# Adding the residual by an accumulating DMA in the final pass, and routing the last batch's second half earlier

**Trace summary.** One profiled execution on the slowest core, in us unless ns is written; L12 is line 12 of the kernel. 1 busy time (PEld: TensorE's weight loads), 2 busy tenths in 40 slices (PEclk: granted clock), 3 DMA queues, 4 the chain that ended last, 5 costly groups with the idle time before them and its releaser, 6 DMA issues. The chain is left out here.

```text
span 1255.4 us, 20410 instructions
## 1 busy us (share of the span) xinstructions
PE 1105.5 (88%) x6744; PEld 1004.4 (80%) x6744; DVE 692.2 (55%) x1727; ACT 516.2 (41%) x913; POOL 413.1 (33%) x349
## 2 busy tenths in 40 slices
PE   3576989998989998989999995999999999999760
PEld 2365878887878887878888885999999999997650
DVE  5554764455763555764556641445455454464885
ACT  2323333443333344333344432545446455454543
POOL 3410543010543010444010554334343434113554
PEclk9767999999999999999999997999999999999995
DMA  4683323023323024323025425335244243164773
GB/s 157 230 311 118 115 92 115 1 88 133 110 93 118 2 85 136 106 93 116 7 76 182 131 85 167 75 76 138 40 119 108 51 126 71 26 183 152 243 257 129
DMA packets 85500, 146.30 MB, mean 117 GB/s; under 512 B 10516, under 2 KB 61848, under 8 KB 85408
## 3 DMA queue, kind: packets, MB, share of 16 engines
q1 hardware_dynamic: 69072, 117.69, 28.0%
q0 software_dynamic: 16336, 27.48, 8.7%
HBM read 76.34 MB, written 68.78 MB: 116 GB/s over the span
## 5 line engine op out<-in xcount | busy, mean ns | idle before, releaser
L1504 DVE TENSOR_TENSOR sb_act<-bank,sb_act 128x512 f32<-128x512 f32 (+2 forms) x240 | 148.6, 619 | 420.9 <-PE bank L1023 347.1
L1021 PE MATMUL bank<-sb_h_hi,sb_wup_lo 128*128 128x512 f32 (+2 forms) x960 | 357.1, 372 | 21.2 <-DVE sb_h_lo L1474 13.6
L1023 PE MATMUL bank<-sb_h_hi,sb_wup_hi 128*128 128x512 f32 (+2 forms) x960 | 354.5, 369 | 0.0
L1022 PE MATMUL bank<-sb_h_lo,sb_wup_hi 128*128 128x512 f32 (+2 forms) x960 | 354.0, 369 | 0.0
L948 ACT ACTIVATE sb_act<-bank 128x512 f32<-128x512 f32 (+2 forms) x240 | 129.8, 541 | 448.9 <-PE bank L1023 345.5
L1021 PE MATMUL bank<-sb_wdn_hi,sb_act_lo 128*128 128x256 f32 (+1 forms) x848 | 251.7, 297 | 27.8 <-DVE sb_act_lo L1480 25.8
L1023 PE MATMUL bank<-sb_wdn_hi,sb_act_hi 128*128 128x256 f32 (+1 forms) x848 | 241.1, 284 | 0.0
L1022 PE MATMUL bank<-sb_wdn_lo,sb_act_hi 128*128 128x256 f32 (+1 forms) x848 | 240.4, 283 | 0.0
L1021 PEld LDWEIGHTS bank<-sb_h_hi,sb_wup_lo 128*128 128x128 f32 x960 | 183.7, 191 | 40.1 <-issue 19.3
L1023 PEld LDWEIGHTS bank<-sb_h_hi,sb_wup_hi 128*128 128x128 f32 x960 | 183.6, 191 | 23.3
L1022 PEld LDWEIGHTS bank<-sb_h_lo,sb_wup_hi 128*128 128x128 f32 x960 | 184.1, 192 | 18.2
(11 more groups left out here) (191 smaller groups left out, 1391.8 us busy)
## 6 DMA issues: line engine op xcount, KB each, us to landing
sb_xin<-in_L_ffn_W_dram SPq DMA_DIRECT2D x28, 512.0 KB
sent_scratch<-sb_act SPq DMA_DIRECT2D x8, 1548.0 KB, 20.0
sb_xin<-in_L_attn_x_dram SPq DMA_DIRECT2D x16, 512.0 KB
sb_x<-in_L_attn_x_dram SPq DMA_DIRECT2D x16, 512.0 KB, 3.9
x_scratch<-sb_x SPq DMA_DIRECT2D x16, 512.0 KB, 3.9
hT_scratch<-sb_hr SPq DMA_DIRECT2D x16, 512.0 KB
sb_hfull<-hT_scratch SPq DMA_DIRECT2D x16, 512.0 KB
y_scratch<-sb_ysb SPq DMA_DIRECT2D x14, 512.0 KB, 4.5
```

What stands on the lines that cost most here:

```text
L1021: t_.matmul(o, a_lo, b_hi, start=start, stop=False, skip_group_check=True)
L1022: t_.matmul(o, a_hi, b_lo, start=False, stop=False, skip_group_check=True)
L1023: return t_.matmul(o, a_hi, b_hi, start=False, stop=stop, skip_group_check=True)
L1504: v.tensor_tensor(act[:, m % 2, 0:c.w], bank[(4 if c.wide and m % 2 else 0) + 1][:, 0:c.w], act[:, m % 2, 0:c.w], ALU.mult).then_inc(act_o ...
```

**Old kernel.**

| | before |
|---|---|
| median of three runs | 1248.09 us |
| the profiled execution's own time | 1257.17 us |
| span of its profile | 1255.4 us |
| TensorE busy in the span | 1105.5 us (88%) |
| VectorE / ScalarE / GpSimd busy | 692.2 (55%) / 516.2 (41%) / 413.1 us (33%) |
| an accumulating indirect DMA on GpSimd (L777), 42 of them, mean | 1826 ns |
| an indirect DMA that sends rows (L711), 64 of them, mean | 1099 ns |
| the same kind of bias operation in the attention part (L1354), one at 657.95 us | 0.15 us |
| TensorE busy from 1120 to 1160 us | 37.34 of 40 us |
| TensorE busy from 1160 to 1180 us | 16.93 of 20 us |
| TensorE busy from 1180 to 1200 us | 14.37 of 20 us |
| TensorE busy from 750 to 760, 760 to 770 us | 5.80, 1.80 of 10 us |
| granted clock from 760 to 770, 770 to 780 us | 0.53, 0.62 |

**Computes.**

```python
x = x + _layernorm(_L0_attn_ref(_layernorm(x), Wqk, Wv, Wo, tau))     # this sum is called x2 below
x = x + _layernorm(_L0_ffn_ref(_layernorm(x), ln_g, ln_b, Wr, W1, W3, W2, W1s, W3s, W2s))
...
# _L0_ffn_ref: layer norm, then for every token the two best of 7 experts by h @ Wr, 732 places per expert
h = _layernorm(x, ln_g, ln_b).reshape(Tn, D)
...
ye = jnp.einsum('ecf,efd->ecd', jax.nn.silu(a) * b, W2)                # routed experts, F = 1024
routed = jnp.zeros((Tn, D), h.dtype).at[tok].add(out_slots)
shared = jax.nn.silu(h @ W1s) * (h @ W3s) @ W2s                        # shared expert, every token
out = routed + SHARED_SCALE * shared
```

**Patch.**

1. x2 is stored in the rows of the output instead of in a scratch. The final pass loads only y (12 buffers instead of 4, with none for x2), normalizes it on ScalarE, and GpSimd issues an indirect DMA that adds the result to the output's rows: one with rows of 1024 values for groups 0 to 13, four (one for each tile of 128 rows) for groups 14 and 15. The adds on VectorE and GpSimd, the loads of x2 and the plain stores are gone.
2. The final pass begins at place 10 instead of 8 of the held chunks, with 11 groups beside them instead of 12; ScalarE's norm is split over two places, and GpSimd adds group g-2 after the power of group g.
3. In the last batch (table `ending`) the second pair's routing steps stand at places 69 to 72 instead of 70 to 76, its sends at 73 and 77 instead of 84 and 88, and the index step at 17 instead of 21. In the other batches the second pair's count, slot and place steps stand two places later.
4. The second pair's counts use PSUM bank 7 instead of 6, and the waits that protect the two banks are changed to fit.

```diff
...
-    x2_d = nc.dram_tensor("x2_scratch", (T, D), F32, kind="Internal").ap()
     sent_d = nc.dram_tensor("sent_scratch", (SENT_ROWS, UW), F32, kind="Internal").ap()
...
     y_d = nc.dram_tensor("y_scratch", (T + SPARE * P, D), F32, kind="Internal").ap()
-    x2_t = x2_d.rearrange("(g t p) d -> g p t d", p=P, t=GT)
     y_t = y_d[0:T, :].rearrange("(g t p) d -> g p t d", p=P, t=GT)
...
     out_d = out.rearrange("b n d -> (b n) d")
+    out_t = out_d.rearrange("(g t p) d -> g p t d", p=P, t=GT)
+    out_near = out_d.rearrange("(r t) d -> r (t d)", t=GT)
...
-        wvT = sb("wvT", [P, KC, D])
-        wo = sb("wo", [P, KC, D])
+        wvo = sb("wvo", [P, 2, KC, D])
+        wvT, wo = wvo[:, 0, :, :], wvo[:, 1, :, :]
...
-        TX, TY = 6, 4
-        last_x = [x2[:, 0, :, :], x2[:, 1, :, :], ln_o[:, :, :], by_tile(own[:, 0:GT * D]),
+        TY = 12
+        last_y = [xin[:, 0, :, :], xin[:, 1, :, :], xn[:, :, :], hr[:, :, :].rearrange("p k (t d) -> p (k t) d", d=D),
+                  by_tile(early[:, 0:GT * D]), wvo[:, :, :, :].rearrange("p a k d -> p (a k) d"),
+                  x2[:, 0, :, :], x2[:, 1, :, :], ln_o[:, :, :], by_tile(own[:, 0:GT * D]),
                   by_tile(rowsf[:, 0:GT * D]), by_tile(rowsf[:, GT * D:2 * GT * D])]
-        last_y = [xin[:, 0, :, :], xin[:, 1, :, :], xn[:, :, :], hr[:, :, :].rearrange("p k (t d) -> p (k t) d", d=D)]
         st = sb("st", [P, GT, 6])
...
         rstd = sb("rstd", [P, GT])
-        nbias = sb("nbias", [P, GT])
-        t_scale = [sb(f"t_scale{k}", [P, GT])[:, :] for k in range(2)]
+        outidx = sb("outidx", [P, NG + HELD * GT], U32)
+        t_scale = [sb(f"t_scale{k}", [P, GT])[:, :] for k in range(3)]
+        t_bias = [sb(f"t_bias{k}", [P, GT])[:, :] for k in range(3)]
         stB = sb("stB", [P, GT, 6])
...
         logits = bank[7][:, 0:GT * 8].rearrange("p (t e) -> p t e", e=8)[:, :, 0:E]
-        counts = bank[6][:, 0:2 * GT * 2 * E]
-        totals = bank[6][:, 2 * GT * 2 * E:(2 * GT + 1) * 2 * E]
+        counts = [bank[6 + pair][:, 0:2 * GT * 2 * E] for pair in range(2)]
+        totals = [bank[6 + pair][:, 2 * GT * 2 * E:(2 * GT + 1) * 2 * E] for pair in range(2)]
...
         t_y = [sem(f"t_y{i}") for i in range(TY)]
-        t_x = [sem(f"t_x{i}") for i in range(TX)]
         t_chain = sem("t_chain")
...
-        LAST0 = 8
-        IN_HELD = min((2 * FM * HELD - LAST0) // 2, NG - 1)
-        LAST_AT = [LAST0 + g * (2 * FM * HELD - LAST0) // IN_HELD for g in range(IN_HELD)]
+        LAST0 = 10
+        BESIDE = min((2 * FM * HELD - LAST0) // 2, NG - 1)
+        LAST_AT = [LAST0 + 2 * (g * (2 * FM * HELD - LAST0) // (2 * BESIDE)) for g in range(BESIDE)]
...
                 timetable[38 + 5 * q + at].append((name, q))
-        for pair, places in enumerate(((59, 59, 61, 62, 63), (70, 72, 74, 75, 76))):
+        ending = [list(now) for now in timetable]
+        for pair, places, table in ((0, (59, 59, 61, 62, 63), timetable), (0, (59, 59, 61, 62, 63), ending),
+                                    (1, (70, 72, 76, 77, 78), timetable), (1, (69, 69, 71, 72, 72), ending)):
             for name, at in zip(("r_top", "r_next", "u_count", "u_slot", "u_place"), places):
-                timetable[at].append((name, pair))
-        for q, at in enumerate((65, 69, 84, 88)):
-            for t in range(GT):
-                timetable[at + t].append((f"u_send{t}", q))
+                table[at].append((name, pair))
+        for firsts, table in (((65, 69, 84, 88), timetable), ((64, 68, 73, 77), ending)):
+            for q, at in enumerate(firsts):
+                for t in range(GT):
+                    table[at + t].append((f"u_send{t}", q))
...
         def attend(steps, place, b):
-            for name, q in timetable[place]:
+            for name, q in (ending if isinstance(b, int) and b == B - 1 else timetable)[place]:
                 if name in steps:
...
-        INDEX_AT = 21
+        INDEX_AT = 17
         CLEAR_AT = range(15, 15 + 32 // CLEAR)
-        def last_add(v, eng, g, tiles, done):
-            eng.wait_ge(t_x[g % TX], 16 * (g // TX + 1))
-            eng.wait_ge(t_act, g + 1)
-            x, y = flat4(last_x[g % TX][:, tiles, :]), flat4(last_y[g % TY][:, tiles, :])
-            v.tensor_tensor(x, x, y, ALU.add).then_inc(done, 1)
-        DVE_TILES, POOL_TILES = slice(0, 1), slice(1, GT)
         block = ctx.enter_context(nc.Block())
...
                 sp.sem_inc(sp_go, 1)
-                sp.dma_start(x2_t[b * GB + q], x2[:, q % 2, :, :]).then_inc(x2_out[q % 2], 16)
+                sp.dma_start(out_t[b * GB + q], x2[:, q % 2, :, :]).then_inc(x2_out[q % 2], 16)
...
             sp.wait_ge(e_exp, 2 * E)
-            for k in range(2):
-                sp.wait_ge(x2_out[k], OPEN + 16 * (NG // 2))
             sp.wait_ge(ht_ps, OPEN + 2 * 2 * E)
-            for k in range(TX):
-                sp.dma_start(last_x[k], last_view(x2_d, k)).then_inc(t_x[k], 16)
             sp.wait_ge(w_lo, PIECES * (E + 2))
             for k in range(2):
+                sp.wait_ge(x2_out[k], OPEN + 16 * (NG // 2))
                 sp.wait_ge(added[k], 16 * HALF * E)
-            for k in range(TY):
-                sp.dma_start(last_y[k], last_view(y_d[0:T, :], k)).then_inc(t_y[k], 16)
-            for h in range(2, HELD):
-                load_held(h)
             for g in range(NG):
-                sp.wait_ge(t_ok, g + 1)
-                sp.wait_ge(t_okp, g + 1)
-                if g + TY < NG:
-                    sp.dma_start(last_y[g % TY], last_view(y_d[0:T, :], g + TY)).then_inc(t_y[g % TY], 16)
-                sp.dma_start(last_view(out_d, g), last_x[g % TX]).then_inc(t_out[g % TX], 16)
-                if 1 <= g and g - 1 + TX < NG:
-                    k = (g - 1) % TX
-                    sp.wait_ge(t_out[k], 16 * ((g - 1) // TX + 1))
-                    sp.dma_start(last_x[k], last_view(x2_d, g - 1 + TX)).then_inc(t_x[k], 16)
-            for k in range(TX):
-                sp.wait_ge(t_out[k], 16 * (-(-(NG - k) // TX)))
+                if g >= TY:
+                    sp.wait_ge(t_out[g % TY], 16 * (GT if g - TY >= FIRST else 1))
+                    sp.sem_inc(sp_go, 1)
+                sp.dma_start(last_y[g % TY], last_view(y_d[0:T, :], g)).then_inc(t_y[g % TY], 16)
+            for g in range(NG):
+                sp.wait_ge(t_out[g % TY], 16 * sum(GT if n >= FIRST else 1 for n in range(g % TY, NG, TY)))
...
+            def last_sum(g):
+                pool.wait_ge(t_act, g + 1)
+                pool.sem_inc(pool_go, 1)
+                y = last_y[g % TY]
+                if g < FIRST:
+                    pool.indirect_dma_start(out_near, bass.IndirectOffsetOnAxis(ap=outidx[:, g:g + 1], axis=0),
+                                            flat4(y), None, compute_op=ALU.add).then_inc(t_out[g % TY], 16)
+                else:
+                    for t in range(GT):
+                        at = NG + (g - FIRST) * GT + t
+                        pool.indirect_dma_start(out_d, bass.IndirectOffsetOnAxis(ap=outidx[:, at:at + 1], axis=0),
+                                                y[:, t, :], None, compute_op=ALU.add).then_inc(t_out[g % TY], 16)
             for g in range(NG):
                 pool.wait_ge(t_var, g + 1)
-                v.tensor_tensor(t_scale[g % 2], veA[:, :], mhalf[:, :], ALU.pow).then_inc(t_rstd, 1)
-                if g > 0:
-                    last_add(v, pool, g - 1, POOL_TILES, t_okp)
-            last_add(v, pool, NG - 1, POOL_TILES, t_okp)
+                v.tensor_tensor(t_scale[g % 3], veA[:, :], mhalf[:, :], ALU.pow).then_inc(t_rstd, 1)
+                if g == 0:
+                    pool.wait_ge(t_idx, 1)
+                    for k in range(2):
+                        pool.wait_ge(x2_out[k], OPEN + 16 * (NG // 2))
+                    pool.sem_inc(pool_go, 1)
+                if g > 1:
+                    last_sum(g - 2)
+            for g in (NG - 2, NG - 1):
+                last_sum(g)
...
             routed_chunks(act_e, body_and_weights)
-            def last_norm(g):
-                act_e.wait_ge(t_nb, g + 1)
+            def last_norm(g, half):
+                if half == 0:
+                    act_e.wait_ge(t_nb, g + 1)
                 y = last_y[g % TY]
-                for t in range(GT):
+                for t in range(2 * half, 2 * half + 2):
                     ins = s.activation(y[:, t, :], y[:, t, :], ACT.Identity,
-                                       scale=t_scale[g % 2][:, t:t + 1], bias=nbias[:, t:t + 1])
-                ins.then_inc(t_act, 1)
+                                       scale=t_scale[g % 3][:, t:t + 1], bias=t_bias[g % 3][:, t:t + 1])
+                if half == 1:
+                    ins.then_inc(t_act, 1)
             def last_pass(place):
-                if place - 2 in LAST_AT:
-                    last_norm(LAST_AT.index(place - 2))
+                at = place - place % 2 - 2
+                if at in LAST_AT:
```

(104 more changed lines are left out.)

**Outcome.** Change in run time: -2.8%.

The changed kernel takes 1212.41 us (median of four runs, 1211.79 to 1217.27), beside 1248.18 us before (1245.04 to 1250.51): ratio 0.9723, 95% interval 0.969 to 0.9757, a gain of 35.8 us. The prediction had named 1230 us, with a range from 1217 to 1243.

The account below looks back on a forecast made before the run. The final pass, paced by GpSimd's powers 6.07 us apart and not by TensorE, was taken as the bound in the held chunks; -20 - 6 + 4 + 9 - 6 = -19 us gave 1229, taken as 1230 us, range 1217 to 1243.

Parts of the forecast that it names:

- the sum: Whole kernel: -20 - 6 + 4 + 9 - 6 = -19 us, so 1229 us, taken as 1230.
- GpSimd's add holds up VectorE's bias: Final pass, held chunks: without GpSimd's add of three tiles the bias takes about 0.15 us instead of 1.80.
- The periods of the final pass: Beside the held chunks 6.07 us falls to about 4.4, twelve give 20 us; groups behind them give 6 more.
- The 4 us for the moved group: Final pass: one group moves from beside the held chunks to behind them, a loss of some 4 us.
- VectorE's own add runs under the power and gives nothing: Final pass: removing VectorE's share of the add, which runs during GpSimd's power, gains 0 us.
- The longer end: After the last power: 18 to 24 us instead of 12, a loss of 6 to 12, say 9.
- The last batch: Change to the experts: routing four places earlier lets GpSimd's last 16 sends start sooner, a gain of about 6 us.
- a little more: Change to the experts: an unsized extra gain from the clock, 0.53 to 0.62 there.
- The way to a slower kernel: Final pass: accumulating DMAs cost about 8 us for each of 16 groups, kernel 1268 us; chance of slower 0.06.

Follow-up runs that it names:

- second profile of the kernel before: The kernel before, unchanged, profiled once more: span 1249.2 us, its own time 1251.05 us.

**Why the prediction was wrong.**

The direction and the cause of the largest gain were right; the size was half of what came. The main cause of the measured 35.8 us, for nearly half of it, is that GpSimd's add of three tiles is gone from the final pass, where it held up a small VectorE operation (the bias) in each group: the changed final pass alone gave 16.9 us, and moving that add to VectorE in the kernel before, with nothing else changed, gave 20.6 us. The rest: counting the places of each batch's second pair of groups in another PSUM bank, two places later, gave 10.8 us with the rest as before, and the earlier routing in the last batch 5.9 us.

- **The step that failed outright: the sum had no term for the batches.** It had terms for the final pass, the end and the change from the last batch to the experts, and left out the second pair's counts in the other bank, two places later, which gain in three batches. The kernel with only that part changed took 1238.2 us, beside 1248.97 before: 10.8 us. TensorE waited 2.3 us in each batch before the counts until VectorE had read the transposes out of the same bank, and its mean granted clock was then 0.66 over 5 us, between its two levels of 2.4 GHz (1.00) and 1.2 GHz (0.50), with matmuls of 128x256 at 0.41 instead of 0.28 us. The later places alone do not do it: with them and one bank the kernel took 1255.6 us, as TensorE then waited 4.0 us for VectorE's reading of the counts.
- **GpSimd's add holds up VectorE's bias: right.** The forecast was that the bias, 1.80 us before, would take about 0.15. With the whole add moved to VectorE, and nothing else, the bias fell from 1.80 to 0.15 us and the kernel from 1248.76 to 1228.11 us. The Trainium skill states the rule in "SBUF — State Buffer", section "Who interferes with whom": a VectorE instruction with two SBUF inputs contends with a GpSimd instruction that reads SBUF, the port pair that they share is an exclusive lock, and the order of issue decides who blocks. The trace agrees for the add: a bias that starts 0.06 us behind it ends with it.
- **The periods of the final pass: under-sized.** A period is the time from one group's power to the next. The forecast had 20 us for the twelve periods beside the held chunks (the two groups of the last batch that TensorE works on at the end) and 6 for the groups behind them, less 4 because one more group stands behind: 22 in all. From the first power to the last it was 27.9 us. The first ten periods gave 15.8 us, near their share of the 20 (16.7); the last five took 32.9 us before and 20.8 after, 12.1 instead of about 5. Two steps failed there. The 4 us for the moved group did not come: there are fifteen periods between the first and the last power wherever the chunks end, and those behind the chunks took 3.6 to 4.6 us after, 6.2 to 8.0 before. And "VectorE's own add runs under the power and gives nothing" holds beside the chunks, but behind them it waited for ScalarE's norm, which had to take the last chunk's result first:

```profile
1220.33 0.43 DVE L451 TENSOR_TENSOR sb_rows<-sb_rows,sb_hr 128x256 f32<-128x256 f32 x1 [3.88 <-ACT sb_hr L1001]
1220.67 1.76 DVE L1582 SCALAR_TENSOR_TENSOR sb_nbias<-sb_mv,sb_t_scale 128x4 f32<-128x4 f32 x1
```

These are rows of the second profile of the kernel before: VectorE is 3.88 us idle in a period of 8.04 us, and the next statistics stand behind it. In the changed kernel VectorE waits for no norm, and the sum follows two groups later on GpSimd; the same period took 3.57 us.
- **The longer end: right.** A loss of 9 us was forecast for the eight accumulating DMAs of the last two groups, and 9.6 us were measured from the last power to the end. It is why the whole changed final pass, at 1232.06 us, gains no more than the moved add alone, at 1228.11 us (16.9 and 20.6 us, each beside its own runs of before; the intervals of the two ratios, 0.9825 to 0.9887 and 0.9814 to 0.9867, overlap), though it is 9.4 us shorter from the first to the last power.
- **The last batch: right.** 6 us and "a little more" were forecast for routing its second pair of groups four places earlier, 5.9 measured with that part alone. Counted from the store of the last transposed group, GpSimd's last 16 sends start 4.1 and 5.9 us sooner than in the two profiles of the kernel before; the first of them then waits 2.55 us for the landing of earlier sends, as forecast. In the changed kernel the stage from that store to the last scatter is 9.0 us shorter, 2.4 us more than with this part alone (432.03 and 429.67 us), and why stays open.
- **The way to a slower kernel, 8 us for each group's accumulating DMA, did not come.** It would have made the final pass last 128 us. Powers 4.35 us apart with one such DMA in each period show that the pass is not held to 8 us a group.

**What to carry to other kernels.**

Go through a diff part by part and give each a term, also the part that reads like upkeep; one that stands in a loop is worth its wait times the trips, and the clock that falls behind the wait. Where two engines take turns on one PSUM bank, moving an instruction in the order can move the wait to the other side: here that took 6.6 us more, and with a second bank it took 10.8 us less. Before replacing an operation on GpSimd by something clever, try it on the engine that it holds up: here a small edit that moved the add brought at least as much as the accumulating DMA, whose eight last issues stand bare at the end. No run has the moved add together with the two routing changes.

**What the runs showed of the hardware.**

- GpSimd's operations don't all hold VectorE up. During its power on 128x4 values VectorE's add of 128x1024 took its usual 1.22 us with both inputs in SBUF, also when the power had started 0.09 us ahead; during GpSimd's add of 128x768 a bias of 0.15 us took 1.80. The other way round, the power is held up: it took 1.01 to 1.04 us alone and 1.01 where it started first, but 1.93 where it started 0.17 us behind VectorE's add, and 1.38 to 1.51 behind VectorE's subtraction of 128x512 with both inputs in SBUF. "Who interferes with whom" in "SBUF — State Buffer" of the Trainium skill calls the shared port pair an exclusive lock, with the order of issue deciding who blocks. The trace agrees for the power behind VectorE's add, and for the bias behind GpSimd's add. It differs for VectorE's add behind the power, which was not blocked; there the measurement decides. These are rows of the kernel with the add moved to VectorE:

```profile
1205.31 1.01 POOL L817 TENSOR_TENSOR sb_t_scale<-sb_veA,sb_mhalf 128x4 f32<-128x4 f32 x1 [5.91 <-DVE sb_veA L1574]
1205.40 1.22 DVE L451 TENSOR_TENSOR sb_x<-sb_x,sb_xin 128x1024 f32<-128x1024 f32 x1 [0.17 <-ACT sb_xin L997]
...
1209.92 1.23 DVE L451 TENSOR_TENSOR sb_x<-sb_x,sb_xin 128x1024 f32<-128x1024 f32 x1
1210.09 1.93 POOL L817 TENSOR_TENSOR sb_t_scale<-sb_veA,sb_mhalf 128x4 f32<-128x4 f32 x1 [3.77 <-DVE sb_veA L1574]
```

- An accumulating indirect DMA to DRAM costs GpSimd nearly the same for 128 rows of 4 KB (1.60 us) as for 128 rows of 1 KB (1.54 us), with 0.2 to 0.3 us between issues. In the changed kernel such an issue took 2.08 us where it started 0.08 us behind a VectorE operation of 0.69 us with both inputs in SBUF, and 2.61 us behind one of 1.23 us (rows below); behind one of 0.69 us with one input in PSUM it stayed at 1.60. Four tiles of a group in one DMA are 1.6 us; as four they are 7.4 us (four times 1.54 + 0.30).

```profile
1184.83 1.23 DVE L1582 TENSOR_TENSOR sb_hr<-sb_hr,sb_ysb 128x1024 f32<-128x1024 f32 x1
1184.92 2.61 POOL L800 DMA_INDIRECT out_dram<-sb_xin,sb_outidx  x1 [0.20 <-issue]
```

- A single profiled execution can differ from the usual one at the same place in each trip of a loop (3.9, 3.8 and 3.8 us instead of 2.3 three times), which reads like a property of the program. Its own time, 1257.17 us beside a median of 1248.09, was the warning.
